# Groups of 1, 1 and 2 tiles in the first layer, all exponent masks on GpSimd, and expert chunks in the order tiles 0 and 1, 3, 2

### Which function is being tuned?

```python
def _L0_attn_ref(x, Wq, Wk, Wv, Wo, gn_weight, gn_bias):      # H = 16 heads of DH = 8
    q, k, v = proj(Wq), proj(Wk), proj(Wv)
    q = _apply_rope(q, cos, sin); k = _apply_rope(k, cos, sin)
    decay = _decay_mask(t, H)                                  # gamma_h ** (n - m), causal
    qk = jnp.einsum('bhtd,bhsd->bhts', q, k) * (1.0 / np.sqrt(DH)) * decay[None]
    out = jnp.einsum('bhts,bhsd->bhtd', qk, v)
    out = group_norm_per_head(out) * gn_weight + gn_bias
    return jnp.einsum('btc,oc->bto', out, Wo)

def _L0_ffn_ref(x, ...):                                       # M = 32, E = 4, K = 2
    h = _rms(x, n1_w)
    q = _rms(heads(wq), qn_w); k = _rms(heads(wk), kn_w); v = heads(wv)
    scores = jnp.where(causal, jnp.einsum('bhqd,bhkd->bhqk', q, k) * HD ** (-0.5), -jnp.inf)
    ao = (softmax(scores) @ v) @ wo.T;  ao[:, :, :M] = 0
    x = x + ao
    xf = _rms(x, n2_w)
    wts = top2_renormalised(softmax(xf @ gate_w.T))
    o0 = _gelu(xf @ e0_up.T) @ e0_down.T
    o1 = jax.nn.silu(xf @ e1_w1.T) * (xf @ e1_w2.T) @ e1_down.T
    o2 = _gelu(_gelu(_gelu(xf @ e2_l1.T) @ e2_l2.T) @ e2_l3.T) @ e2_l4.T
    o3 = _gelu(_gelu(xf @ e3_down.T) @ e3_up.T) @ e3_out.T
    moe = sum(wts[:, e:e+1] * o_e);  moe[:, :, :M] = 0
    return x + moe

x = x + _L0_attn_ref(_layernorm(x), ...)
x = x + _L0_ffn_ref(_layernorm(x), ...)
```

### What does the change do?

The first layer gets group lists of its own: the layer norm in front keeps two halves (`LEAD`), and all from the split of queries and keys to the second layer's query and key norms goes in groups of tile 0, tile 1, and tiles 2 and 3 (`FIRST`, `MID`, `SECOND`). The transposes S1 and S2 take one tile with all heads, where they took one half with half of the heads. The maxima are transposed and moved by DMA once for each half x of the heads of a tile, so eight times where it was four. MK is gone: GpSimd masks all diagonal blocks. The squares ahead of the last norm (T2) go from ScalarE and a reduction on VectorE to one VectorE instruction for each tile that sums as it multiplies. The clearing of two buffers becomes a step of its own (CL). The chunks of the experts are tiles 0 and 1, tile 3, tile 2. The table of steps is new.

```diff
-CHUNKS = ((0, 2), (2, 1), (3, 1))
+LEAD = ((0, 2), (2, 2))
+FIRST = ((0, 1), (1, 1), (2, 2))
+MID = ((0, 1), (1, 1), (2, 2))
+SECOND = ((0, 1), (1, 1), (2, 2))
+CHUNKS = ((0, 2), (3, 1), (2, 1))
...
-WM 34, LN 0, XT 0, LN 1, Q1 0, Q1 1, XT 1, RP 0, WM 1, Q1 2, V1 0, RP 1, HI 1 0 0, HI 1 1 0
...
+WM 32, CL 1, LN 0, XT 0, Q1 0, LN 1, Q1 1, XT 1, Q1 2, RP 0, RP 1, Q1 3, CL 0, HI 1 0 0
+HI 1 1 0, V1 0, HI 1 0 1, LO 1 1 0, HI 1 1 1, RP 2, QT 0, LO 1 0 1, V1 1, QT 1, LO 1 0 0, LO 1 1 1, V1 2, S1 1 0
+RP 3, S1 0 1, S1 0 0, HI 1 1 2, ST 0, ST 1, LO 1 1 2, S1 1 1, ST 2, HI 1 0 2, LO 1 0 2, SC 0 0, SC 0 1, S1 1 2
+S1 1 3, S1 0 2, SC 1 0, SC 1 1, RO 0, SC 2 1, SC 2 0, N1 0, GV 0, S1 0 3, GR 0, RO 1, QT 2, WM 2
+GN 0, N1 1, GV 1, SC 3 0, GR 1, GN 1, V1 3, SC 3 1, ON 0, RO 2, ON 1, WO1 0, WO1 1, RO 3
+WM 4, X1 0, X1 1, N1 2, HN 0, HN 1, H 0, GV 2, H 1, GR 2, Q2 0, GN 2, HV 0, Q2 1
+WM 5, HR 0, WQ 0, ON 2, HV 1, WQ 1, HR 1, RM 0, RM 1, HI 2 1 0, HI 2 0 0, HI 2 1 1, HI 2 0 1, LO 2 0 0
+WM 10, LO 2 1 0, LO 2 0 1, WO1 2, S2 0 0, S2 1 0, LO 2 1 1, X1 2, S2 0 1, Z 0, S2 1 1, MX 0 1 0, MX 0 1 1, HN 2
+MX 0 0 1, MX 1 1 1, MT 0 1, H 2, MX 1 1 0, Q2 2, SH 0 1, Q2 3, MX 0 0 0, EX 0 1 0 0, HV 2, MT 0 0, WQ 2, HR 2
+RM 2, SH 0 0, EX 0 1 0 1, MX 1 0 1, WM 12, HI 2 0 2, MT 1 1, HI 2 1 2, Z 1, LO 2 0 2, LO 2 1 2, MX 1 0 0, EX 0 0 0 0, SH 1 1
+EX 0 0 0 1, S2 0 3, S2 1 2, S2 1 3, MT 1 0, EX 1 1 0 0, EX 1 1 0 1, MX 3 0 1, SH 1 0, PV 0 0 0, PV 0 1 0, EX 1 0 0 0, OT 0, MX 3 0 0
+EX 1 0 0 1, WM 8, MX 3 1 0, MT 3 0, PV 1 0 0, MX 3 1 1, S2 0 2, SH 3 0, EX 3 0 1 0, PV 1 1 0, N2 0, OT 1, MT 3 1, N2 1
+EX 3 0 1 1, MX 2 1 0, AO 0, WM 2, EX 3 0 0 0, SH 3 1, WO2 0, Y 0, T2 0, EX 3 0 0 1, EX 3 1 0 1, MX 2 0 0, WM 5, T3 0
+EX 3 1 1 1, MX 2 0 1, XF 0, PV 3 0 0, G 0, Z 2, MT 2 0, MX 2 1 1, PV 3 0 1, SH 2 0, EX 3 1 0 0, EX 3 1 1 0, U 0, MT 2 1
+H1 0, EX 2 0 0 1, SH 2 1, PV 3 1 0, EX 2 0 1 1, EX 2 0 1 0, EX 2 0 0 0, GT 0, PV 3 1 1, OT 3, EX 2 1 1 0, EX 2 1 0 1, EX 2 1 0 0, EX 2 1 1 1
+D3 0, L1 0, N2 3, PV 2 0 0, PV 2 0 1, PV 2 1 0, PV 2 1 1, AO 1, U0 0, GX 0, OT 2, WO2 1, N2 2, L2 0
+AO 2, U3 0, Y 1, T2 1, T3 1, XF 1, WO2 2, L3 0, Y 2, T2 2, RT 0, T3 2, DA 0, U 1
+GT 1, DA 1, XF 2, L1 1, G 1, GX 1, U 2, L1 2, G 2, D3 1, RT 1, L2 1, U0 1, D3 2
+U3 1, H1 1, GT 2, H1 2, GX 2, U3 2, DB 0, RT 2, U0 2, L2 2, DA 3, DA 2, OUT 0, L3 1
+L3 2, DB 1, OUT 1, DB 2, OUT 2
...
-            def maxima_transposed(t):
-                until("max_read", [NTH["MX", t, x, j, a] for x in range(X) for j in range(J) for a in range(2 if t >= PT else 1)])
-                dst, = fill(("MT", t))
-                P.transpose(dst[0:J * G, 0:128], mneg[:, t].rearrange("p j g -> p (j g)"), ident).then_inc(filled, 1)
+            def maxima_transposed(t, x):
+                until("max_read", [NTH["MX", t, x, j, a] for j in range(J) for a in range(2 if t >= PT else 1)])
+                dst, = fill(("MT", t, x))
+                P.transpose(dst[0:J * 2, 0:128], mneg[:, t, x].rearrange("p j a -> p (j a)"), ident).then_inc(filled, 1)
...
             def scores(t, x, kp, pair):
-                pe.wait_ge(shift_ready[t], 16)
+                pe.wait_ge(shift_ready[t][x], 16)
...
-                    until("exp_masked", [NTH["DG", t, x, j] for j in range(0, J, 1 if t >= PT else 2)])
-                    if t < PT:
-                        pe.wait_ge(S["exp_bounded"], NTH["MK", t, x])
+                    until("exp_masked", [NTH["DG", t, x, j] for j in range(J)])
...
-            def bounded(t, x):
-                for j in range(1, J, 2):
-                    dve.wait_ge(S["exp_done"], NTH["EX", t, x, t // 2, j])
-                    diag = p2[t, x, t // 2][:, j, :, t % 2, :]
-                    last = V.tensor_tensor(diag, diag, keep[:].unsqueeze(1).broadcast_to([128, 2, 128]), ALU.min)
-                last.then_inc(S["exp_bounded"], 1)
...
             def exponents(t, x, kp, pair):                      # GpSimd
                 for j in (2 * pair, 2 * pair + 1):
-                    if t < PT and j % 2:
-                        continue
                     pool.wait_ge(S["exp_done"], NTH["EX", t, x, kp, j])
...
-                dve.wait_ge(S["ysq_ready"], NTH["T2", c])
-                step(V.tensor_reduce(bsum[:, 0, 0:n], o1[:, of_chunk(c), :], AX.X, ALU.add))
+                dve.wait_ge(S["y_ready"], NTH["Y", c])
+                for i, t in enumerate(chunk(c)):
+                    last = V.scalar_tensor_tensor(o1[:, t, :], z[:, t, :], 1.0 / C, z[:, t, :], ALU.mult, ALU.mult, accum_out=bsum[:, 0, i:i + 1])
+                step(last)
```

More of the change, by code:

```diff
@@ L67 @@
[L67 to L71, removed]
@@ L80, with chunk, index @@
 """
 ORDER = [(s.split()[0], *map(int, s.split()[1:])) for line in TABLE.strip().splitlines() for s in line.split(",") if s.strip()]
-def chunk(c):
-    return range(CHUNKS[c][0], CHUNKS[c][0] + CHUNKS[c][1])
+def chunk(c, groups=CHUNKS):
+    return range(groups[c][0], groups[c][0] + groups[c][1])
+def index(groups, t):
+    return [i for i in range(len(groups)) if t in chunk(i, groups)][0]
 def keys(t, kp):
@@ L129, in ordinals @@
                 count(u, u[0])
-            if u[0] == "EX" and u[1] in keys(u[1], u[3]) and (u[1] >= PT or u[4] % 2 == 0):
+            if u[0] == "EX" and u[1] in keys(u[1], u[3]):
                 count(("DG", u[1], u[2], u[4]), "DG")
@@ L255, in build @@
         tile_at = [X * J * 2 * 128 * t * (t + 1) // 2 for t in range(NT)]
-        p1 = [p[:, tile_at[PT * h]:tile_at[PT * h] + PT * J * T].rearrange("p (t j n) -> p t j n", t=PT, j=J) for h in range(HALVES)]
+        p1 = [p[:, tile_at[t]:tile_at[t] + J * T].rearrange("p (j n) -> p j n", j=J) for t in range(NT)]
         p2 = {}
@@ L274, in build @@
         mv = sb("mv", [128, 2, NT, 2])
[L275 to L279, removed]
+        group_s, group_v, group_l, group_y, group_t = (sb(f"group_{n}", [128, NT, H]) for n in "svlyt")
+        heads_s, heads_v, heads_l, heads_y, heads_t = (sb(f"heads_{n}", [128, NT, 2 * H]) for n in "svlyt")
+        lead_v, lead_y = (sb(f"lead_{n}", [128, NT]) for n in "vy")
+        z_v, z_y = (sb(f"z_{n}", [128, NT]) for n in "vy")
+        h_v, h_y = (sb(f"h_{n}", [128, NT]) for n in "vy")
         tail_v, tail_y = (sb(f"tail_{n}", [128, len(CHUNKS), PT]) for n in "vy")
-        mneg = sb("mneg", [128, NT, J, G])
-        mT = sb("mT", [J * G, NT, 128], f32r)
+        mneg = sb("mneg", [128, NT, X, J, 2])
+        mT = sb("mT", [J * 2, NT, X, 128], f32r)
         rcp = sb("rcp", [128, NT, H])
@@ L291, in build @@
         loaded = {name: sem(name + "_loaded") for name in LOADS}
-        shift_ready = [sem(f"shift_ready{t}") for t in range(NT)]
+        shift_ready = [[sem(f"shift_ready{t}_{x}") for x in range(X)] for t in range(NT)]
         out_stored = sem("out_stored")
@@ L318, in bank, with columns, part, by_tile @@
             return banks[BANK[u]]
[L320 to L324, removed]
         def tile(t):
             return slice(128 * t, 128 * t + 128)
[L329 to L336, removed]
+        def columns(groups, i):
+            return slice(128 * groups[i][0], 128 * (groups[i][0] + groups[i][1]))
+        def part(groups, i):
+            return slice(groups[i][0], groups[i][0] + groups[i][1])
+        def by_tile(src, groups, i):
+            return src[:, 0:128 * groups[i][1]].rearrange("p (t c) -> p t c", c=128)
+        def flat(ap):
+            return ap.rearrange("p t c -> p (t c)")
         def heads(ap):
@@ L410, in xt @@
                 once(loaded["first"], 16)
-                transposed(("XT", h), [nat[:, t, :] for t in tiles(h)])
+                transposed(("XT", h), [nat[:, t, :] for t in chunk(h, LEAD)])
             def q1(t):
-                pe.wait_ge(S["xnT_ready"], NTH["XT", t // PT])
+                pe.wait_ge(S["xnT_ready"], NTH["XT", index(LEAD, t)])
                 product(("Q1", t), [cT[:, tile(t)]], w["qkv1"], 3 * C)
             def qt(h):
-                pe.wait_ge(S["qk1_ready"], NTH["RP", PT * h + PT - 1])
@@ L419, in qt @@
-                transposed(("QT", h), [qk[:, 0, t, :] for t in tiles(h)])
+                pe.wait_ge(S["qk1_ready"], NTH["RP", chunk(h, FIRST)[-1]])
+                transposed(("QT", h), [qk[:, 0, t, :] for t in chunk(h, FIRST)])
             def st(h):
-                pe.wait_ge(S["qk1_ready"], NTH["RP", PT * h + PT - 1])
-                pe.wait_ge(S["v1_ready"], NTH["V1", PT * h + PT - 1])
+                ts = [t for t in chunk(h, FIRST) if t < NT - 1]
+                pe.wait_ge(S["qk1_ready"], NTH["RP", ts[-1]])
@@ L424, in st @@
+                pe.wait_ge(S["v1_ready"], NTH["V1", ts[-1]])
                 dst, = fill(("ST", h))
[L425 to L428, removed]
+                for i, t in enumerate(ts):
+                    last = P.matmul(dst[:, tile(i)], qk[:, 1, t, :], values(v1x, t, SHIFT), start=True, stop=True,
+                                    skip_group_check=True)
@@ L429, in st, with stacked @@
                 last.then_inc(filled, 1)
```

(104 more changed lines are left out.)

122 lines of the change are left out of this document (55 added, 67 removed).

### Where does the old version spend its time?

The page is one execution under the profiler, slowest core; times in us unless marked ns, Lnnn a source line. Parts: engine busy times, 40 slices in busy tenths (PEclk is TensorE's granted clock), DMA queues, the critical chain, the costliest instruction groups (busy, mean ns, idle before and its releaser), DMA issues.

```text
span 118.9 us, 3191 instructions; the slowest of 8 cores (116.8 to 118.9 us)
## 1 busy us (share of the span) xinstructions
PE 106.2 (89%) x1233; PEld 83.7 (70%) x1233; DVE 80.7 (68%) x259; ACT 68.7 (58%) x162; POOL 36.5 (31%) x70
## 2 busy tenths in 40 slices
PE   6957988978966689799799999999999999999992
PEld 4733687857742476377587687778868889999991
DVE  0258799159635669979899989768375035669872
ACT  4011699495048472539757555989897981563320
POOL 7039108017461010113203122630944350423000
PEclk9999999997699999999999999999999999999999
DMA  1999910000000000000000000000000000001001
GB/s 37 276 283 327 314 49 0 0 3 6 0 0 3 6 0 0 0 3 0 6 3 3 8 1 0 8 0 0 8 0 6 0 6 0 0 0 47 3 0 44
DMA packets 2062, 4.30 MB, mean 36 GB/s; under 512 B 192, under 2 KB 1280, under 8 KB 1920
## 3 DMA queue, kind: packets, MB, share of 16 engines
q1 hardware_dynamic: 1904, 3.84, 10.9%
q10 hardware_dynamic: 144, 0.26, 0.6%
HBM read 3.81 MB, written 0.26 MB: 34 GB/s over the span
## 4 chain that ended last, share of the span: by engine, by line
PE 57%; DVE 20%; ACT 11%; DMA 4%; POOL 3%; issue 3%; DVEq 0%
PE bank L588 12%; DVE mneg L912 7%; PE bank L529 6%; PE bank L595 6%; PE bank L552 6%; PE bank L398 6%; PE bank L405 5%; PE bank L462 4%; PE bank L502 4%; DMA x_in<-x_dram 4%; PE bank L626 3%; ACT q_s L674 2%; PE bank L507 2%; PE bank L444 1%; POOL gl L1091 1%
## 5 line engine op out<-in xcount | busy, mean ns | idle before, releaser
L912 DVE TENSOR_REDUCE mneg<-bank 128x1 f32<-128x384 f32 (+3 forms) x48 | 25.5, 594 | 2.1 <-PE bank L507 1.9
L717 ACT ACTIVATE p<-bank 128x512 f32<-128x512 f32 (+1 forms) x48 | 21.5, 533 | 3.8 <-PE bank L529 3.5
L626 PE MATMUL bank<-zeros 128*128 128x256 bf16 x111 | 16.3, 295 | 1.1 <-DVE zeros L1037 1.1
L1068 POOL TENSOR_SCALAR_AFFINE_SELECT p<-p 128x256 f32<-128x256 f32 x24 | 9.9, 424 | 23.3 <-ACT p L717 22.8
L747 ACT ACTIVATE p<-bank 128x256 f32<-128x256 f32 (+2 forms) x21 | 8.8, 435 | 10.2 <-PE bank L588 9.8
L626 PEld LDWEIGHTS bank<-zeros 128*128 128x128 bf16 x111 | 11.4, 106 | 3.6 <-DVE zeros L1037 1.1
L529 PE MATMUL bank<-q_s,k_s 32*128 32x128 f32 x160 | 10.9, 283 | 0.1
L529 PEld LDWEIGHTS bank<-q_s,k_s 32*128 32x128 f32 x160 | 8.8, 185 | 2.8 <-issue 2.6
L552 PE MATMUL bank<-p,v2x 128*32 128x128 f32 x320 | 10.6, 275 | 0.0
L588 PE MATMUL bank<-p,sb_experts 128*128 128x128 f32 (+1 forms) x60 | 10.4, 313 | 0.0
L588 PE MATMUL bank<-xfT,sb_experts 128*128 128x128 f32 (+1 forms) x54 | 9.8, 316 | 0.0
(11 more groups left out here) (145 smaller groups left out, 189.1 us busy)
## 6 DMA issues: line engine op xcount, KB each, us to landing
sb_experts<-experts_dram SPq DMA_DIRECT2D x1, 1600.0 KB, 13.0
sb_rope<-rope_dram SPq DMA_DIRECT2D x2, 512.0 KB, 6.6
sb_third<-third_dram SPq DMA_DIRECT2D x1, 322.0 KB, 8.5
sb_second<-second_dram SPq DMA_DIRECT2D x1, 258.5 KB, 6.7
sb_first<-first_dram ACTq DMA_DIRECT2D x1, 256.0 KB, 3.8
x_in<-x_dram SPq DMA_DIRECT2D x2, 128.0 KB, 4.2
out_dram<-x_in SPq DMA_DIRECT2D x1, 128.0 KB, 3.7
out_dram<-x_in SPq DMA_DIRECT2D x2, 64.0 KB, 1.5
```

The lines of the kernel that those rows point to most:

```text
L626: P.matmul(banks[b][:, 0:TH], zeros[:, 0:128], zeros[:, 0:TH], start=True, stop=True, skip_group_check=True)
L717: A_(p2[t, x, kp][:, j].rearrange("p a k n -> p (a k n)"), src[:, 0:256 * len(keys(t, kp))], ACT.Exp, scale=float(D) ** -0.5).then_inc(S[" ...
L912: V.tensor_reduce(out, scores, AX.X, ALU.max, negate=True).then_inc(S["max_read"], 1)
L1068: Q.affine_select(out=diag, in_=diag, compare_op=ALU.is_ge, fill=0.0, base=0, pattern=[[0, 2], [1, 128]], channel_multiplier=-1).then_inc( ...
```

### What were the times without the change?

| what | us |
|---|---|
| median of three runs, slowest core | 122.22 |
| the profiled execution, its own time | 120.64 |
| its span on the slowest core | 118.9 |
| TensorE matmuls busy | 106.2 |
| VectorE busy | 80.7 |
| ScalarE busy | 68.7 |
| GpSimd busy | 36.5 |

### Did it help?

The edit saved 3.5% of the run time.

The changed kernel takes 117.41 us (median of four runs, 117.24 to 117.66), the kernel before 122.3 us in the same comparison (121.25 to 123.95). The ratio is 0.9646, with a 95% interval of 0.9572 to 0.972: 4.3 us faster, with 3.4 to 5.2 us as its interval. Each ratio leaves out the slow executions of both kernels (the cores of one die held back together, or a time over 1.5% above the fastest), so it can differ from the quotient of the two medians.

What follows compares the result with a forecast made beforehand. After start-up TensorE and VectorE limit in turn, VectorE between 43 and 76 us, TensorE from 88 us. Of 3.1 + 1.5 us on VectorE's path 1.5 us is given back, leaving about 3 us: 119.3 us, range 116.8 to 121.8 us.

Steps and rivals of the forecast that it cites:

- the two gains in the sum: On VectorE's path: 3.1 us from removing 8 minima and 1.5 us from its long stretch starting earlier.
- the minima: 8 minima taken off VectorE, 3.1 us, all in the stretch where VectorE was held to be the limit.
- the 1.5 us that it gave back: Part of the 3.1 + 1.5 us gained on VectorE's path, counted as given back, leaving about 3 us.
- a granted clock of 0.93: Clock in a norm chain where TensorE idles 3.4 of 13 us; the third group was feared to repeat that chain.
- Fewer zeros as saved work: TensorE: 80 matmuls of zeros instead of 111; 29 dropped behind the start, 4.3 us; such matmuls on the path for 3%.
- Tile 0 at its maxima 1 to 2 us earlier: Tile 0 reaches its maxima without waiting for tile 1, which may start VectorE's long stretch 1 to 2 us earlier.
- Expert work of tiles 0 and 1 kept for the end: Gives TensorE something to do while the last two chunks pass their norms; no size given.
- The cost of a third group: Some 20 short VectorE instructions in the norm chains, 2 to 3 us, mostly between 15 and 43 us, where VectorE has room.
- The four more transposes of maxima: Work added on TensorE, some 0.5 us.
- The rival that ended slower: Third group repeats a norm chain with TensorE idle, and GpSimd's masks delay values: near 124 us; slower by over 1%: 0.13.
- GpSimd's masks in series: 8 more masks of 0.42 us; in the slower case they hold up the values of tiles 0 and 1.

### Why the time fell, and where the prediction was right or wrong

The forecast was 119.3 us, in a range of 116.8 to 121.8 us and with faster as the likeliest outcome. The time is 117.41 us: the direction and the range held, and the gain was larger than forecast, 4.3 to 4.9 us where about 3 us were expected. At full clock the change gains 2.6 us, close to the 3 us forecast, but in part by luck: of the two gains in the sum the larger one was mis-sized (the minima, 3.1 us for a measured 0.7), and the 1.5 us that it gave back for added work were not seen ahead of the maxima. The rest of the gain is a term that the sum did not have.

**The main cause is the groups of 1, 1 and 2 tiles with the table laid out for them, and they work in two ways.** With two halves put back into the changed kernel it took 125.9 us, more than the 122.3 us of the kernel before. Of the gain, a good half is TensorE's clock. In each of 19 runs of the kernel before, 3 to 8 of the 8 cores had a mean clock under 0.99. Its trace shows the fall on three cores: half of the clock for some 3 us, behind a wait of 1.3 us for the group norm. A core that falls like this reaches the maxima 1.6 us later (38.8 to 38.9 against 37.2 to 37.3 us from its first statistics), and the slowest core sets the time; in 15 of the 19 runs its mean clock was 0.955 to 0.972, two to three times the loss of the traced 0.986. Eight matmuls of zeros in that wait, and nothing else, took the kernel before from 122.56 to 119.72 us, while the work on a core at full clock kept its times to 0.1 us. In the changed kernel no core had a mean clock under 0.996 in any of four runs. The other 2.3 us, from 119.72 to 117.41 us, are the schedule: on cores at full clock the work ends 2.6 us earlier, 1.9 us of it already at the first matmul of the maxima. The timed runs agree: cores with a mean clock of 0.996 or more span 117.3 us on average before (58 cores) and 114.5 us after (32 cores). The Trainium skill, on its page "TensorE: Matmul & The Clock Gate" (Part 1), says that the clock has two levels, with the low one as the default that activity lifts; the windows at 0.50 and 1.00 and the effect of the zeros agree.

- **The step that failed: the clock.** The prediction read a granted clock of 0.93 between 20 and 43 us in the kernel before and put it under the dangers of the change. It was a cost already being paid, and on some cores only; the sum has no term for getting it back. That term is 2.4 us by the ratio of the run with eight zeros, and 2.8 us by its medians.
- **Fewer zeros as saved work: wrong.** The prediction named 29 dropped matmuls of zeros as 4.3 us of TensorE time, partly on the path, though its closing sum does not hold them. In the stretch of the maxima, zeros fell from 6.3 to 3.6 us of busy time and the stretch stayed at 38.2 us: they fill waits. Adding eight made the kernel before 2.8 us faster.
- **The minima, 3.1 us off the engine that limits: the mechanism was there, the size was not.** With half of the masks of tiles 0 and 1 back on VectorE as these minima the kernel took 118.08 us, 0.7 us more. VectorE was called the limit because it was busy for 29.3 of 33 us; but in the changed kernel its reductions wait 5.0 us for TensorE, and the minima put back took up 1.9 us of such waits (5.0 us fell to 3.1).
- **Tile 0 at its maxima 1 to 2 us earlier: right,** 1.9 us. The stretch of the maxima then runs as long as before, so all of it is kept.
- **Expert work of tiles 0 and 1 kept for the end, as filling for TensorE: not tested by itself.** From the last maximum to the end the changed kernel needs 0.7 us less, which fits. What was tested is the order of the last two tiles: with tiles 2 and 3 exchanged and the clock held up by 11 zeros it ended 1.8 us later; without those zeros the exchange took 123.8 us. A likely reason is that the exponents of the larger tile then come last, but TensorE's wait of 0.32 us for them explains only a part.
- **The cost of a third group: right.** VectorE is busy for 29.0 us up to the first maxima where it was 26.5 us, the 2 to 3 us foreseen, and the first maxima still come earlier. The four more transposes of maxima, put at 0.5 us, took 1.1 us of TensorE (2.2 us against 1.1).
- **The rival that ended slower, with the third group bringing longer waits at a low clock: its mechanism acts, but in the halves.** The longest waits of TensorE were 3.0 and 1.4 us with halves in the new table, and 1.4 and 1.1 us with the groups. GpSimd's masks in series did not hold up the values either: with half of them back on VectorE the kernel was slower, not faster.

The undone parts (the halves, the minima and the exchange) add up to more than the gain: at full clock 3.7, 0.7 and 1.8 us against 2.6 us. None of them had its table laid out anew, and two of them carry added zeros, so each is best read as an upper bound for its part. Left open is why nearly the same waits draw the clock down in one table and not in the other. TensorE's waits for VectorE in the first layer, core 6 before and then core 2 after (line waited for: us in total, times, longest):

```profile
PE bank L398 <- DVE nat L864: 1.7, 2, 1.3
PE bank L398 <- DVE stack_k L827: 1.5, 1, 1.5
```

```profile
PE bank L399 <- DVE stack_q L824: 2.1, 2, 1.4
...
PE bank L399 <- DVE nat L863: 1.1, 1, 1.1
```

The changed kernel keeps one wait of 1.1 us for the group norm and one of 1.4 us, where the kernel before had 1.3 and 1.5 us, and its clock stays up. Also not tried were the transposes of the maxima by half and the moved squares on their own.

### What carries over to other kernels?

Read the granted clock core by core before costing a change: a mean of 0.986 was 1.6 us on the cores that had it, and it can be tested alone by filling the wait ahead of the fall with idle matmuls. Matmuls that fill waits are not work to be saved; what counts is whether the wait behind them gets shorter. A busy share of 90% does not make an engine the limit: put the suspected work back and see how much of it returns.

### What was not expected of the hardware?

A wait of TensorE of 1.3 us was followed by half of the clock on three of eight cores running the same instructions, and eight matmuls of zeros, 1.05 us of work, prevented nearly all of it. One reordering of tiles left TensorE idle for a few tenths of a microsecond more per 4 us window on its slowest core (3.74 and 3.76 of 4.00 us busy). There some 6.8 us at half of the clock followed, twice (0.76, 0.50 and 0.89 as the means of the three windows of the first), and the fall cost 4.8 us on top of what the order costs at full clock. The idle time of a window does not tell by itself whether the clock falls: another core of the same execution was busy for only 3.32 us in the first of these windows and kept 1.00 there, and with 11 zeros added a window of 3.68 us stayed at 1.00 too.
